# Expert outputs dense by row halves, the up projection in 64x64 quadrants, and the narrow wait-carrying products dropped

### Which function is being tuned?

```python
hidden = gelu(einsum('bsd,ad->bsa', x, down_W) + down_b)          # 256 -> 64
expert_out = einsum('bsa,boa->bso', hidden, expert_W[id]) + expert_b[id]
hidden = expert_out + domain_emb[id]
x = layernorm(einsum('bsa,da->bsd', hidden, up_W) + up_b + x)     # 64 -> 256
# then: modulated layernorm, 16-head attention with a bias and a mask, a
# feed-forward block of 1024, a rotation by two angles, and a gated low-rank response
...
```

### What does the change do?

The 64 features of the experts stay at 64 rows, but the two row halves now hold two different tiles: half r has tile 2c+r of pair c. The down projection, the expert numbers and the biases are laid out to match (two further loads and four small copies in the setup), and `eh` shrinks to 128x256 without zeros and is written by one operation. The up projection becomes eight 64x64 by 256 products, which go to two banks by row half. The identity products ahead of scores and experts are gone; their waits move into the group ahead of them (`scores_ready`, `expert_ready`, `up_ready`). Some banks are exchanged, and the response product and its VectorE operations come ahead of the first scores and softmax of the next supertile.

```diff
-        eh = sb("eh", [P, ST, P])
+        eh = sb("eh", [P, ST, S])
...
-                (ti[:], a["tstep"]), (tokf[:], a["tokf"]), (cols[:], a["cols"]), (idi[:], a["ids_tok"]), (eri[:], a["ids_row"]),
+                (ti[:], a["tstep"]), (tokf[:], a["tokf"]), (cols[:], a["cols"]), (idi[:, 0], a["ids_tok"]),
+                (idi[0:A, 1], a["ids_tok"][A:P]), (idi[A:P, 1], a["ids_tok"][0:A]), (eri[:], a["ids_row"]),
...
-                    if i == 2:
-                        link(gp.memset(eh[:], 0.0))
-                    elif i in (3, 4, 5, 6):
+                    if i in (3, 4, 5, 6):
...
-                    for h in range(TILE_B):
+                    for r in range(2):
                         for k in range(KC):
-                            xv = xta[:, b, k].rearrange("p (i h q) -> p i h q", i=ST, h=TILE_B)
-                            last = mm(ps_l[h * A:(h + 1) * A, b, 0:ST * S], wdown[:, k, :], xv[:, :, h, :],
+                            xv = xta[:, b, k].rearrange("p (c r t) -> p c r t", r=2, t=P)
+                            last = mm(ps_l[r * A:(r + 1) * A, b, 0:ST * S], wdown[:, k, :], xv[:, :, r, :],
                                       start=(k == 0), stop=(k == KC - 1))
...
-                    link(v.tensor_copy(idf[:, 0, :], idi[:]))
+                    for r in range(2):
+                        own = slice(r * A, (r + 1) * A)
+                        for h in range(TILE_B):
+                            link(v.tensor_copy(idf[own, 0, h::TILE_B], idi[own, int(h != r), r::2]))
...
         bank_of = dict(
-            y2r0=0, y2r1=2, wo0=1, wo1=0, ex=2, yr0=1, yr1=2, x2r0=3, x2r1=2, ta0=3, tb0=0, up0=1, up1=0, proj=2,
-            ta1=3, tb1=0, hr0=1, hr1=3, g1=0, g2=1, w1_0=3, w1_1=1, w1_2=0, w1_3=1, ta2=3, tb2=2, w1_4=0, w1_5=3,
-            w2a_0=2, w2a_1=0, xr0=3, xr1=2, w1_6=0, w1_7=1, ta3=2, tb3=3, q0=0, q1=1, v0=2, v1=0, k0=3, k1=1,
-            w2b_0=2, resp0=1, resp1=3, w2b_1=0, ct0=3, ct1=1)
+            y2r0=0, y2r1=2, wo0=1, wo1=0, ex=3, yr0=1, yr1=2, x2r0=3, x2r1=2, ta0=3, tb0=0, up0=1, up1=2, proj=0,
+            ta1=3, tb1=2, hr0=1, hr1=3, g1=2, g2=1, w1_0=3, w1_1=1, w1_2=2, w1_3=1, ta2=3, tb2=0, w1_4=2, w1_5=3,
+            w2a_0=0, w2a_1=2, xr0=3, xr1=0, w1_6=2, w1_7=1, ta3=0, tb3=3, q0=2, q1=1, v0=0, v1=2, k0=3, k1=1,
+            w2b_0=0, resp0=1, resp1=3, w2b_1=2, ct0=3, ct1=1)
...
-            def scores(i, s, j):
+            def scores_ready(i, s):
                 if i == 0:
 
                     pe.wait_ge(front_act.sem, front_act.at("k1", s))
...
-                mm(ps_s[:, 0, 0:ST], ident[:], eps[:], start=True, stop=True)
+
+            def scores(i, s):
...
-            def probs_t(i, s, j):
+            def probs_t(i, s, j, front=False):
...
                     for m in range(4):
+                        if i == 0 and b == 1 and m == 3 and front:
+
+                            up_ready(j + 1, j)
                         last = tr(ps[:, m * P:(m + 1) * P], p2[:, b * 4 + m, :], ident[:])
...
             def context(i, s, j):
+                if i in (0, 1):
+
+                    scores_ready(i + 2, s)
...
-            def expert(s, j):
-                ps = bank("ex", front_dve, "ex", s, j)
-
+            def expert_ready(s, j):
+                bank("ex", front_dve, "ex", s, j)
                 pe.wait_ge(g_in, (s + 1) * (16 * ST))
                 pe.wait_ge(gel_in, (s + 1) * 16)
 
-                mm(ps[:, ST * S:ST * S + ST], ident[:], eps[:], start=True, stop=True)
+            def expert(s):
+                ps = rb("ex")
...
-            def up(s, j):
+            def up_ready(s, j):
                 pe.wait_ge(front_dve.sem, front_dve.at("ex", s))
                 for b in range(2):
-                    ps = bank(f"up{b}", front_dve, f"up{b}", s, j)
-                    for i in range(2):
-                        last = mm(ps[:, i * D:(i + 1) * D], eh[:, 2 * b + i, :], wup[:], start=True, stop=True)
-                    last.then_inc(*front_pe.step(f"up{b}"))
+                    bank(f"up{b}", front_dve, f"up{b}", s, j)
+
+            def up(s):
+                for c in range(2):
+                    for h, r in ((0, 0), (1, 1), (1, 0), (0, 1)):
+                        rows_r = slice(r * A, (r + 1) * A)
+                        last = mm(rb(f"up{r}")[h * S:(h + 1) * S, c * D:(c + 1) * D], eh[rows_r, c * TILE_B + h, :], wup[rows_r, :],
+                                  start=True, stop=True)
+                last.then_inc(front_pe.sem, 2)
+                front_pe.next += 2
...
-            def out_proj(s, j):
+            def out_proj(s, j, front, att):
                 pe.wait_ge(att_dve.sem, att_dve.at("cn1", s))
                 for m in range(KC):
                     ps = bank(f"wo{m}", post_dve, f"wo{m}", s, j)
                     for k in range(KC):
+                        if m == KC - 1 and k == KC - 1:
+
+                            if front: expert_ready(j + 1, j)
+                            if att: scores_ready(1, j)
...
-                if att: context(0, j, j); scores(2, j, j)
+                if att: probs_t(0, j, j, front)
+                elif front: up_ready(f, j)
+                if front: up(f)
+                if att: context(0, j, j); scores(2, j)
...
-                if front: scores(0, f, j)
+                if front: scores_ready(0, f)
                 if rear: response(r, j)
+                if front: scores(0, f)
                 if post: ff2(1, 1, p, j)
...
-                for h in range(TILE_B):
-                    r = slice(h * A, (h + 1) * A)
-                    last = v.tensor_tensor(eh[r, :, h * S:(h + 1) * S], rb("ex")[r, 0:ST * S].rearrange("p (i q) -> p i q", i=ST),
-                                           bias_e[r, bass.ds(s * ST, ST)].unsqueeze(2).to_broadcast([A, ST, S]), ALU.add)
-                last.then_inc(*front_dve.step("ex"))
+                v.tensor_tensor(eh[:], rb("ex")[:, 0:ST * S].rearrange("p (c q) -> p c q", c=ST),
+                                bias_e[:, bass.ds(s * ST, ST)].unsqueeze(2).to_broadcast([P, ST, S]),
+                                ALU.add).then_inc(*front_dve.step("ex"))
...
-                    v.tensor_tensor(tok[:, 2 * b:2 * b + 2, :], rb(f"up{b}").rearrange("p (i d) -> p i d", i=2),
-                                    xin[:, 0, 2 * b:2 * b + 2, :], ALU.add).then_inc(*front_dve.step(f"up{b}"))
+                    v.tensor_tensor(tok[:, b::2, :], rb(f"up{b}").rearrange("p (i d) -> p i d", i=2),
+                                    xin[:, 0, b::2, :], ALU.add).then_inc(*front_dve.step(f"up{b}"))
...
+                if rear: response(r)
                 if front: softmax(0, f)
-                if rear: response(r)
                 if post: ff2b(1, p)
```

More of the change, by code:

```diff
@@ L192, in build @@
             tokf = tmp("tokf", [P, 3, NT])
-            idi = tmp("idi", [P, NT], I32)
+            idi = tmp("idi", [P, 2, NT], I32)
             idf = tmp("idf", [P, 4, NT])
@@ L380, in _ @@
                         pe.wait_ge(dchain, D_ADA)
-                        hot = erf_[:].rearrange("e t (j h) -> e t j h", h=TILE_B)
-                        for h in range(TILE_B):
+                        hot = erf_[:].rearrange("e t (c r h) -> e t c r h", r=2, h=TILE_B)
+                        for r in range(2):
                             for t in range(2):
-                                last = mm(ps_o[h * A:(h + 1) * A, 1, 0:NT], etab[:, t, :], hot[:, t, :, h],
+                                last = mm(ps_o[r * A:(r + 1) * A, 1, 0:NT], etab[:, t, :], hot[:, t, :, r, :],
                                           start=(t == 0), stop=(t == 1))
@@ L961, in rnd @@
                 if rear: to_tokens("y2r", rear_pe, rear_dve, "rot", "w2b_1", r, j)
-                if post: out_proj(p, j)
-                if front: expert(f, j)
-                if att: scores(1, j, j)
+                if post:
+                    out_proj(p, j, front, att)
+                else:
+                    if front: expert_ready(f, j)
+                    if att: scores_ready(1, j)
+                if front: expert(f)
+                if att: scores(1, j)
                 if post: to_tokens("yr", post_pe, post_act, "y", "wo1", p, j)
@@ L968, in rnd @@
                     to_features("x2r", x2, rear_pe, rear_act, "x2t", r, j)
-                if att: probs_t(0, j, j)
-                if front: up(f, j)
-                if att: context(0, j, j); scores(2, j, j)
+                if att: probs_t(0, j, j, front)
+                elif front: up_ready(f, j)
+                if front: up(f)
+                if att: context(0, j, j); scores(2, j)
                 if rear:
@@ L979, in rnd @@
                 if rear: gate1(r, j)
-                if att: context(1, j, j); scores(3, j, j)
+                if att: context(1, j, j); scores(3, j)
                 if rear: gate2(r, j)
@@ L1410 @@
 D_RED = 15
-D_ID = 24
-D_EMB = 27
-D_ADA = 43
+D_ID = 27
+D_EMB = 30
+D_ADA = 46
```

### What did one profiled run look like?

How to read it: one execution, slowest core, us unless ns; L and a number is a source line. 1 busy time by engine, 2 the same in 40 slices (tenths; PEclk the granted TensorE clock), 3 DMA queues, 4 the chain that set the end, 5 groups by cost and what they waited for, 6 DMA issues and landing times.

```text
span 1253.7 us, 22098 instructions
## 1 busy us (share of the span) xinstructions
PE 1143.6 (91%) x7440; PEld 719.8 (57%) x7440; DVE 888.5 (71%) x1802; ACT 586.7 (47%) x1059; POOL 605.7 (48%) x595
## 2 busy tenths in 40 slices
PE   5899576799999999999999999999999999999985
PEld 2455444465666565656565656565656566665553
DVE  6765427495969696969696969696969687877543
ACT  3343042454545455545454545455454636364431
POOL 3213365546474646373737473737464655544110
PEclk9855577899999999999999999999999999999998
DMA  6323302001111212121202020212121212020000
GB/s 222 101 89 101 105 5 93 17 31 48 38 71 38 71 38 71 38 71 38 71 27 82 21 88 21 71 38 71 38 71 38 71 38 71 17 67 18 17 1 33
DMA packets 27607, 70.67 MB, mean 56 GB/s; under 512 B 4725, under 2 KB 11449, under 8 KB 27577
## 3 DMA queue, kind: packets, MB, share of 16 engines
q1 hardware_dynamic: 25528, 68.18, 15.9%
q0 software_dynamic: 2048, 2.10, 0.7%
HBM read 59.78 MB, written 10.49 MB: 56 GB/s over the span
## 4 chain that ended last, share of the span: by engine, by line
PE 61%; DVE 9%; issue 9%; ACT 8%; POOL 1%; DVEq 0%; POOLq 0%; ACTq 0%
PE ps_l L910 10%; PE ps_l L926 9%; PE ps_l L864 7%; ACT kbd L1235 6%; PE ps_s L793 5%; PE ps_l L883 5%; PE ps_l L874 5%; PE ps_l L804 4%; PE ps_o L816 3%; PE ps_l L847 2%; PE ps_l L939 2%; DVE fs L1019 2%; PE ps_l L900 2%; DVE xin L1157 2%; PE ps_s L788 2%
## 5 line engine op out<-in xcount | busy, mean ns | idle before, releaser
L926 PE MATMUL ps_l<-big,w 128*128 128x512 f32 x512 | 231.8, 596 | 0.0
L1360 POOL TENSOR_TENSOR fs<-fs,mx 128x1024 f32<-128x1024 f32 x64 | 127.3, 1989 | 169.2 <-DVE mx L1021 169.2
L1262 ACT ACTIVATE tz<-ps_l,tanh_b 128x512 f32<-128x512 f32 x128 | 88.1, 688 | 161.8 <-DVE big L1109 127.3
L926 PEld LDWEIGHTS ps_l<-big,w 128*128 128x128 f32 x512 | 94.7, 190 | 102.4 <-issue 98.9
L1109 DVE SCALAR_TENSOR_TENSOR big<-tz 128x512 f32<-128x512 f32 x128 | 120.4, 965 | 32.1 <-ACT tz L1263 31.6
L1355 POOL TENSOR_TENSOR fs<-fs,maskneg 128x1024 f32<-128x1024 f32 x64 | 134.0, 2118 | 0.0
L1019 DVE TENSOR_TENSOR fs<-ps_s,fs 128x1024 f32<-128x1024 f32 x64 | 77.8, 1216 | 63.1 <-PE ps_s L793 63.1
L1214 ACT ACTIVATE fs<-fs 128x1024 f32<-128x1024 f32 x64 | 67.7, 1058 | 116.2 <-POOL fs L1360 115.8
L1119 DVE SCALAR_TENSOR_TENSOR yt<-ps_l,cols,yt 128x512 f32<-128x512 f32 x32 | 24.0, 751 | 126.5 <-PE ps_l L926 126.5
L1219 ACT ACTIVATE ptr<-ps_l 128x512 f32<-128x512 f32 x128 | 69.6, 598 | 69.5 <-PE ps_l L804 69.5
L910 PE MATMUL ps_l<-hh,w1h 128*128 128x512 f32 x256 | 87.1, 421 | 3.0 <-DVE yt L1115 1.6
(11 more groups left out here) (223 smaller groups left out, 2336.8 us busy)
## 6 DMA issues: line engine op xcount, KB each, us to landing
fs<-in_fside SPq DMA_DIRECT2D x64, 512.0 KB, 4.2
xin<-in_x SPq DMA_DIRECT2D x32, 512.0 KB, 3.6
out<-xin SPq DMA_DIRECT2D x16, 512.0 KB, 2.6
w<-in_w SPq DMA_DIRECT2D x2, 1024.0 KB, 7.4
gel<-gout SPq DMA_DIRECT2D x16, 128.0 KB, 1.7
gcur<-gel SPq DMA_DIRECT2D x16, 128.0 KB, 2.0
wsel<-in_expert_w,gnow POOLq DMA_INDIRECT x64, 3.0
mask<-in_mask SPq DMA_DIRECT2D x1, 512.0 KB
```

Of the source, the lines that this page charges most:

```text
L926: last = mm(ps[:], w2[:, f, m * P:(m + 1) * P], big[:, f, :], start=(f == first), stop=(f == end - 1))
L1262: fn(tz[:, f % 2, 0, :], rb(f"w1_{f}"), ACT.Tanh, bias=tanh_b1[:, f:f + 1], scale=0.851)
L1360: gp.tensor_tensor(fs[i][:], fs[i][:], mx[:, i, :].unsqueeze(2).to_broadcast([P, H, S]), ALU.subtract).then_inc(*by_pool[i].step(f"sub{i}"))
```

### How long did it take before?

| | |
|---|---|
| median of three runs | 1255.4 us (1255.24 to 1255.42) |
| profiled execution, its time | 1255.49 us |
| span of its profile | 1253.7 us |
| TensorE products busy (PE) | 1143.6 us, 91% |
| VectorE busy (DVE) | 888.5 us, 71% |
| ScalarE busy (ACT) | 586.7 us, 47% |
| GpSimd busy (POOL) | 605.7 us, 48% |
| share of TensorE in the chain that ended last | 61% |

### What happened to the run time?

The kernel now needs 1.5% less time.

The kernel after takes 1236.71 us (four runs, 1235.54 to 1236.83) against 1255.41 us before (four runs, 1255.24 to 1256.06): a ratio of 0.9848, 95% interval 0.9831 to 0.9865. It is 18.7 us faster; 28 us were forecast, and the time lies inside the range.

A forecast was written before the change was run, and what follows sets the result against it. TensorE was taken to bound the main loop: 39 us saved in 16 rounds, less 8 us for waits, 2 to 4 us for other engines and about 1 us setup, left about 28 us: 1227 us predicted, range 1214 to 1241.

The forecast's parts named there:

- Prices of the parts: TensorE savings a round: up projection 0.94 us, four narrow products ahead of scores 1.28 us, those ahead of experts 0.2 us each.
- I take 2 to 4 us back for these: Whole-run loss from context products waiting for ScalarE's eviction and VectorE, over 90% busy, keeping pace with faster TensorE: 2 to 4 us.
- The sum: Whole run: 39 us saved on TensorE, less moved waits, engines keeping pace and longer setup, leaving about 28 us.
- The quadrants: Up projection as eight 64x64 by 256-column products, timed like one scores group: 1.02 us instead of 1.96, saving 0.94 us a round.
- the 39: TensorE time saved over 16 rounds, 2.4 us a round, if nothing came back: 39 us.
- The moved waits: Waits shifted into earlier groups still interrupt TensorE's products, about 0.1 us each by estimate, 8 us in all.
- The wait for the keys: TensorE's wait for ScalarE's key evictions, 14.2 us over the run, was to stay where it is.
- The setup: Longer setup chain, three more copies and two more loads, costing about 1 us.
- The way to the slower side: VectorE and ScalarE cannot follow; earlier waits stall TensorE, say 3 us a round, giving 1265 us; chance of slower 0.04.

### Why was the prediction right in direction and range, and 9 us too high in gain?

- **The main cause of the outcome.** The change takes some 2.6 us of TensorE out of each round: 0.94 us for the up projection, 0.64 us for the narrow products ahead of the third and the fourth tile's scores, 0.68 us for those ahead of the experts and the second tile's scores, 0.32 us for the one ahead of the first's. The round got shorter by only 1.23 us, and the largest loss, 1.0 us, went to waits for VectorE. Between its first operation on the second tile's scores and its write of `pj`, the low part of the basis projection, VectorE took 19.95 us before and still takes 19.60 us. What TensorE saves inside that stretch turns into a longer wait at its end (4.6 us before, 15.5 us after over the run), and what it saves outside counts. The wait is for a bank: the transpositions of the third tile need the one that holds the projection until VectorE has read it.
- **What shows it.** With the narrow products back inside the stretch alone the kernel took 1236.8 us, the same as without them, and with the others back outside it took 1246.8 us. With three of four statistics of one normalisation left out, so with 1 us a round less for VectorE and TensorE's work unchanged, the kernel took 1223.0 us. With all four statistics moved behind that write in the kernel before and in the kernel after, so that neither waited there, the change was worth 30.5 us (1271.9 to 1241.4).
- **Prices of the parts: right.** The prediction read the up projection in quadrants as 1.02 us instead of 1.96 us, from the scores group of the same shape, and measured it was exactly that. The narrow products were put at 1.28 us for the four ahead of scores and 0.2 us ahead of the experts. Those ahead of the experts and the second tile's scores gave 0.68 us together (626.24 to 628.40, now 618.18 to 619.66), where 0.52 us was counted.
- **The step that failed.** It was "I take 2 to 4 us back for these", for VectorE and ScalarE having to keep pace with a faster TensorE. The mechanism was named, from VectorE's slices at over 90%, but its size was wrong. The wait for the low part of the projection grew by 0.83 us a round and a wait for VectorE ahead of the first feed-forward product came to 0.18 us: 1.0 us in each of the 13 steady rounds, in which all four stages run, is 13 us, not 2 to 4. The wait of 0.35 us a round for the same write stood in the trace of before and was not read. It said that VectorE was already the later of the two at that place, so that nothing saved ahead of it could count beyond the idle time of VectorE that hung on TensorE, 0.26 and 0.62 us. Only 0.35 us of these came back, as the second lay beside a subtraction of GpSimd behind which VectorE's next operation ended anyway.
- **The range held by its width.** The sum gave 26 to 28 us, of which the prediction took the upper end, and 18.7 us came. The range, 27 us wide, took that in; that the time lies inside it does not make the term right.
- **The quadrants.** They were to give 0.94 us a round, 15 us of the 39. They lie wholly inside the stretch, and with their products done twice a round took 63.57 us instead of 63.43 us, so 0.14 us more, where the full price is 0.87 us. The kernel took 1241.0 us, 4.3 us more, but the four runs lie 8.5 us apart. So in this kernel the quadrants themselves earn little, and more than half of the gain comes from the narrow products outside the stretch: 10.1 us of 18.7. No run assigns the remaining gain of the steady rounds to a part.
- **The moved waits: right in kind, a little smaller.** The prediction took 0.1 us for each of five, 8 us in all. In the steady round the output projection up to the experts takes 0.09 us more (3.51 to 3.60 us). The stretch from the first tile's transpositions to the up projection takes 0.18 us more: the last transposition now waits for the eviction of the transposed features, which ends at 622.79 us, and starts at 622.84 us. The wait for the keys, which was to stay, grew by 0.12 us (0.47 to 0.59). That is 0.4 us a round, 5 us in 13 rounds.
- **The setup: right.** "About 1 us" was forecast: the last product of the setup starts at 137.10 us instead of 135.74 us, 1.36 us later.
- **The way to the slower side** (3 us a round lost) did not come: some 1.4 us a round was lost, in all.
- **Where the 18.7 us lies.** The products that feed the basis projection in the rear stage first run in the first steady round. Their first started 3.7 us earlier, although the setup took 1.4 us more, so the rounds before gained about 5 us; how was not tried. Their last started 18.5 us earlier. The 14.8 us between are twelve periods of 1.23 us, and the three rounds behind the steady ones gave nothing. Of these products, before and then after (duration min/median/max in ns, then the first and the last start in us):

```profile
L939 PE MATMUL ps_l<-ht,basis_p x64: 592/592/1141, 312.3 to 1245.3; 128*96 128x512 f32 x64
```

```profile
L958 PE MATMUL ps_l<-ht,basis_p x64: 592/592/1167, 308.6 to 1226.8; 128*96 128x512 f32 x64
```

The Trainium skill, "TensorEngine Tiling (Array Packing)", section "Performance Considerations", says that tiling speeds up TensorE but not the evacuation of PSUM, which may then become the bottleneck. This trace agrees in kind: the up projection became 1.9 times faster (1.96 to 1.02 us), and TensorE waits for a bank that VectorE has not read yet. But reading PSUM is only part of what holds VectorE: three score additions, `tok`, `hl` and `pj` are some 6.9 us of the 19.6 us.

### What carries over to other kernels?

Before pricing a saving on the busiest engine, look for a wait, however short, between the place of the saving and the next point where engines meet: a wait of 0.35 us a round for VectorE meant that at most VectorE's own gaps ahead of it could be won. Ask also why the engine waits: here it was for a bank and not for data. Another bank for it, or an earlier place for `pj` in VectorE's program, was not tried. A saving counts by where it stands: the same narrow product was worth nothing in one stretch and most of its time in another. To find whether an engine is the limit, leave a piece of its work out. Moving the piece to a later place can make a new wait, and then the time of one kernel decides nothing; the same move in both kernels still did, by the difference.

### What did the runs show of the hardware that was not expected?

A wait costs TensorE more than its idle time. Two groups of four transpositions and the start of the next product take 0.79 us at one go and 1.36 us with an idle time of 0.35 us between them, so the interruption takes another 0.22 us. With an idle time of 1.18 us after the change it is 2.19 us, so again 0.22 us.

VectorE's gelu products, 0.69 us as a rule, took 2.99 us for two while GpSimd subtracted the maxima, and that subtraction took 2.28 us where its median is 1.90 us. The subtraction and the second product, after:

```profile
635.95 2.28 POOL L1383 TENSOR_TENSOR fs<-fs,mx 128x1024 f32<-128x1024 f32 x1 [1.07 <-DVE mx L1046]
636.39 2.39 DVE L1132 SCALAR_TENSOR_TENSOR big<-tz 128x512 f32<-128x512 f32 x1
```

That is 1.6 us a round in the very stretch that sets the pace; before it was 1.0 us (one product of 1.70 us). The Trainium skill, "SBUF — State Buffer", section "SBUF: two separate sides", says that a VectorE operation with two SBUF inputs and a GpSimd operation that reads SBUF take a shared pair of ports in turn, whole instructions at a time. The traces agree, and by their times each waited for the other once: the first product began 0.16 us ahead of the subtraction, which then took 0.38 us more than its median, and the second product, begun during the subtraction, ended 0.55 us behind it. In the kernel before it ended 0.56 us behind it.
